# Softmax with Exp on ScalarE, q2 as 16-bit integers turned by DMA, and paired small work in a cross-attention and BitLinear FFN kernel

**Profile.** How to read it: one execution, slowest core, us unless ns; L and a number is a source line. 1 busy time by engine, 2 the same in 40 slices (tenths; PEclk the granted TensorE clock), 3 DMA queues, 4 the chain that set the end, 5 groups by cost and what they waited for, 6 DMA issues and landing times.

```text
span 534.7 us, 8259 instructions
## 1 busy us (share of the span) xinstructions
PE 448.5 (84%) x2468; PEld 240.2 (45%) x2468; DVE 487.3 (91%) x809; ACT 424.4 (79%) x494; POOL 424.1 (79%) x677
## 2 busy tenths in 40 slices
PE   0658797599889996999879997899699986986977
PEld 0536244444554454544444454445364443333443
DVE  3899799999999999999999999999999999978892
ACT  2622297869999997898978997899868898999963
POOL 0324664989999999899989997896889889999963
PEclk9955799579989998899999999999889998999799
DMA  8895630422230504123330523040410210001012
GB/s 341 288 323 203 251 112 25 153 79 59 62 118 21 177 13 147 59 67 113 98 99 20 179 79 118 21 162 17 137 42 28 92 40 20 23 19 39 20 41 80
DMA packets 27228, 53.27 MB, mean 100 GB/s; under 512 B 3752, under 2 KB 3760, under 8 KB 26416
## 3 DMA queue, kind: packets, MB, share of 16 engines
q1 hardware_dynamic: 27184, 52.74, 28.8%
HBM read 44.31 MB, written 8.39 MB: 99 GB/s over the span
## 4 chain that ended last, share of the span: by engine, by line
DVE 53%; issue 19%; POOL 13%; PE 7%; DMA 5%; SPq 1%; DVEq 0%; POOLq 0%
DVE am L878 7%; DVE hid L864 7%; DVE hid L873 6%; DVE den L826 5%; DVE xs L838 4%; DMA ctxT<-in_ctxT_dram 3%; DVE st L841 3%; POOL hid L686 3%; DVE am L847 3%; DVE st L803 3%; DVE xs L896 2%; DVE score L813 2%; DMA ctx<-in_ctx_dram 2%; PE acc L405 2%; DVE prob L829 1%
## 5 line engine op out<-in xcount | busy, mean ns | idle before, releaser
L405 PE MATMUL acc<-w2q,q2T 128*128 128x512 bf16 x512 | 125.2, 392 | 12.3 <-ACT q2T L529 11.8
L382 PE MATMUL z<-w1q,q1T 128*128 128x512 bf16 x512 | 125.0, 388 | 0.0
L504 ACT ACTIVATE hid<-z,zs 128x1024 f32<-128x1024 f32 x64 | 70.1, 1108 | 34.8 <-PE z L382 34.6
L873 DVE SCALAR_TENSOR_TENSOR hid<-hid,rstd,beta 128x2048 f32<-128x2048 f32 x32 | 81.0, 2532 | 2.6 <-POOL rstd L675 2.2
L405 PEld LDWEIGHTS acc<-w2q,q2T 128*128 128x128 bf16 x512 | 49.6, 101 | 69.9 <-issue 17.5
L686 POOL TENSOR_SCALAR hid<-hid,kq 128x1024 f32<-128x1024 f32 x64 | 75.6, 1184 | 5.7 <-DVE kq L889 5.7
L382 PEld LDWEIGHTS z<-w1q,q1T 128*128 128x128 bf16 x512 | 45.5, 99 | 75.2 <-issue 31.3
L864 DVE SCALAR_TENSOR_TENSOR hid<-hid,nmu,gain 128x2048 f32<-128x2048 f32 x32 | 78.4, 2450 | 0.0
L529 ACT ACTIVATE q2T<-z,c_less 128x1024 bf16<-128x1024 f16 x64 | 69.7, 1102 | 7.9 <-PE z L393 7.9
L878 DVE TENSOR_REDUCE am<-hid 128x1 f32<-128x2048 f32 x32 | 72.6, 2268 | 0.0
L637 POOL TENSOR_TENSOR xs<-xs,b2bc 128x512 f32<-128x512 f32 x32 | 64.2, 2017 | 2.7 <-DMA b2bc<-in_b_dram 2.7
(11 more groups left out here) (99 smaller groups left out, 819.5 us busy)
## 6 DMA issues: line engine op xcount, KB each, us to landing
xs<-in_x_dram SPq DMA_DIRECT2D x32, 256.0 KB, 3.9
ctx<-in_ctx_dram SPq DMA_DIRECT2D x32, 256.0 KB, 4.1
xT<-in_xT_dram SPq DMA_DIRECT2D x32, 256.0 KB, 2.7
ctxT<-in_ctxT_dram SPq DMA_DIRECT2D x32, 256.0 KB, 3.3
out_dram<-xs SPq DMA_DIRECT2D x32, 256.0 KB, 2.0
hid<-in_w1T_dram SPq DMA_DIRECT2D x4, 1024.0 KB, 7.7
hid<-in_w2T_dram SPq DMA_DIRECT2D x4, 1024.0 KB, 8.7
gain<-in_g_dram SPq DMA_DIRECT2D x1, 1024.0 KB, 8.8
```

What stands on the lines that cost most here:

```text
L382: mm = pe.matmul(z_ps[h][:, c * CH:(c + 1) * CH], q1T[:, t % 4, k * P:(k + 1) * P], w1q[:, k, f0:f0 + CH], start=False, stop=(k == DC - 1))
L405: mm = pe.matmul(acc[t % 2][:, :], q2T[:, t % 2, c * P:(c + 1) * P], w2q[:, c, :], start=(c == 0), stop=(c == FC - 1))
L504: act.activation(hid[:, t % HR, half(h)], z_ps[h][:, :], ACT.Silu, scale=zs[:, t:t + 1]).then_inc(s_silu[h], 1)
L873: dve.scalar_tensor_tensor(out=hh, in0=hh, scalar=rstd[:, t:t + 1], in1=beta[:, :], op0=ALU.mult, op1=ALU.add).then_inc(s_l, 1)
```

**Timings so far.**

- median of 3 runs: 537.47 us (535.94 to 539.46)
- profiled execution: 536.45 us, its span 534.7 us
- mean granted TensorE clock: 0.926
- busy: PE 448.5 (84%), DVE 487.3 (91%), ACT 424.4 (79%), POOL 424.1 (79%)

**Reference program.**

```python
y = layernorm(x)                                   # no gain
scores = (y @ ctx.T) / sqrt(512); scores = where(mask, scores, -1e30)
x = x + softmax(scores) @ ctx                      # ctx: 128 rows of 512 for each tile
h = layernorm(x)
h = silu(bitlinear(h, w1, b1))                     # 512 -> 2048
h = layernorm(gelu(h)) * ln_g + ln_b
out = x + bitlinear(h, w2, b2)                     # 2048 -> 512

def bitlinear(x, w, b):
    x = x * rsqrt(mean(x * x) + 1e-5)
    s = 127 / clip(max|x|, 1e-5);  xq = clip(round(x * s), -128, 127) / s
    r = 1 / clip(mean|w|, 1e-5);   wq = clip(round(w * r), -1, 1) / r
    return xq @ wq.T + b
```

**Modification.** ScalarE's Tanh and VectorE's three passes behind it become one Exp on ScalarE that also sums its row. The column sums are made for two tiles at once and have a buffer and an eviction of their own. q2 is written by GpSimd as 16-bit integers over the first quarter of its `hid` buffer, turned by one DMA of the Sync queue into `q2T`, and converted to bf16 in place by VectorE. GpSimd does four of its small steps for two tiles at once, and one negation goes. ctxT has four buffers instead of two. Every engine's list of operations is in a new order, with new offsets.

```diff
 # Sync
+            def load_xT(t):
+                wait(sp, s_score, t - 1)
+                sp.dma_start(xT[:, t % 2, :, :], xT_in[t, :, :, :]).then_inc(s_xT[t % 2], 16)
+            def load_ctxT(t):
+                wait(sp, s_score, t - 3)
+                wait(sp, s_csp, t // 2 - 1)
+                sp.dma_start(ctxT[:, t % 4, :, :], ctxT_in[t, :, :, :]).then_inc(s_ctxT[t % 4], 16)
+            def transpose_q2(t):
+                sp.wait_ge(s_q2, t + 1)
+                wait(sp, s_acc[1], t - 1)
+                sp.dma_start(q2T_of(t).bitcast(I16), q2_of(t), transpose=True).then_inc(s_q2Tp[t % 2], 16)
...
 # Sync, the order for four tiles
+            for g in range(NT // G + 5):
                 t = G * g
+                on(t - 5, transpose_q2)
                 on(t + 6, load_ctxT)
+                on(t + 7, load_ctxT)
+                on(t + 6, load_xT)
+                on(t + 8, load_ctxT)
+                if g + 2 < NT // G:
+                    load_mask(g + 2)
                 on(t - 7, store)
+                on(t + 7, load_xT)
+                on(t + 8, load_xT)
+                on(t + 5, load_ctx)
                 on(t - 6, store)
                 on(t + 9, load_x)
+                on(t + 6, load_ctx)
+                on(t + 7, load_ctx)
+                on(t + 9, load_ctxT)
+                on(t - 4, transpose_q2)
+                on(t - 5, store)
+                on(t - 3, transpose_q2)
...
 # TensorE
+            def column_sums(t):
...
+                for c in range(DC):
+                    mm = pe.matmul(csum_ps, ones[:, :], ctxT[:, t % 4:t % 4 + 2, c, :], start=(c == 0), stop=(c == DC - 1))
+                mm.then_inc(s_csp, 1)
             def turn_probs(t):
-                if t + 2 < NT:
-                    pe.wait_ge(s_ctxT[t % 2], landed(t + 2, 2))
-                    for c in range(DC):
-                        mm = pe.matmul(csum_ps, ones[:, :], ctxT[:, t % 2, c, :], start=(c == 0), stop=(c == DC - 1))
...
-            def transpose_q2(t, h):
-                wait(pe, s_silu[h], min(t + FIRST_BEFORE_TURN[h][t % G], NT - 1) + 1)
-                wait(pe, s_q2T[h], t)
-                pe.wait_ge(s_q2[h], t + 1)
-                q2 = q2_of(t)
-                for c in range(FC // 2):
-                    f0 = h * HALF + c * P
-                    mm = pe.transpose(t_ps[h][:, c * P:(c + 1) * P], q2[:, f0:f0 + P, 0], ident_h[:, :])
-                mm.then_inc(s_q2Tp[h], 1)
...
             def second_product(t, h):
-                pe.wait_ge(s_q2T[h], t + 1)
+                pe.wait_ge(s_q2T, t + 1)
 # ScalarE
-                act.activation(th[:, t % 2, :], score[:, t % 2, 0:P], ACT.Tanh, bias=nbias[:, t:t + 1],
-                               scale=rs1[:, t:t + 1]).then_inc(s_th, 1)
+                act.activation(prob[:, t % 4, :], score[:, t % 4, :], ACT.Exp, bias=nbias[:, t:t + 1],
+                               scale=rs1[:, t:t + 1], accum_out=psum_p[:, t:t + 1]).then_inc(s_prob, 1)
+                act.activation(csum[:, t // 2 % 2, :, :].rearrange("p a b -> p (a b)"), csum_ps, ACT.Copy).then_inc(s_csum, 1)
...
             def silu(t, h):
-                wait(act, s_q2Tp[h], t - HR + 1)
+                if t >= HR:
+                    act.wait_ge(s_q2Tp[t % 2], landed(t - HR, 2))
...
-            def copy_q2T(t, h):
-                act.wait_ge(s_q2Tp[h], t + 1)
-                wait(act, s_acc[h], t - 1)
-                act.activation(q2T[:, t % 2, half(h)], t_ps[h], ACT.Identity, bias=c_less[:, 0:1]).then_inc(s_q2T[h], 1)
 # GpSimd
             def centre_x1(t):
-                pool.tensor_scalar(nm2[:, t:t + 1], mv2[:, t, 0:1], -1.0, 0.0, ALU.mult, ALU.add).then_inc(s_pv2, 1)
...
             def gelu_rstd(t):
+                two = slice(t, t + 2)
+                pool.wait_ge(s_var, t + 2)
+                pool.tensor_scalar(ve[:, two], vsum[:, two], 1.0 / FF ** 3, EPS, ALU.mult, ALU.add).then_inc(s_ve, 1)
...
+            def round_q2(t):
                 pool.wait_ge(s_kq2, t + 1)
-                hh = hid[:, t % HR, half(h)]
-                pool.tensor_scalar(hh, hh, kq2[:, t:t + 1], MAGIC, ALU.mult, ALU.add).then_inc(s_q2[h], 1)
+                pool.tensor_scalar(q2_of(t), hid[:, t % HR, :], kq2[:, t:t + 1], 1.0, ALU.mult, ALU.mult).then_inc(s_q2, 1)
 # VectorE
-            def probabilities(t):
-
-                dve.wait_ge(s_th, t + 1)
-                dve.tensor_scalar(den[:, t % 2, 0:P], th[:, t % 2, :], -1.0, 1.0, ALU.mult, ALU.add).then_inc(s_den, 1)
-                dve.wait_ge(s_den, t + 1)
-                dve.reciprocal(den[:, t % 2, 0:P], den[:, t % 2, 0:P]).then_inc(s_rden, 1)
-                dve.wait_ge(s_rden, t + 1)
-                wait(dve, s_pTp, t - 1)
-                dve.tensor_scalar(prob[:, t % 2, :], den[:, t % 2, :], -0.5, 0.0, ALU.add, ALU.add,
-                                  accum_out=psum_p[:, t:t + 1]).then_inc(s_prob, 1)
+            def prob_sum(t):
                 dve.wait_ge(s_prob, t + 1)
                 dve.reciprocal(rsum[:, t:t + 1], psum_p[:, t:t + 1]).then_inc(s_rsum, 1)
...
+            def convert_q2T(t):
+                dve.wait_ge(s_q2Tp[t % 2], landed(t, 2))
+                dve.tensor_copy(q2T[:, t % 2, :], q2T[:, t % 2, :].bitcast(I16)).then_inc(s_q2T, 1)
```

More of the change, by code:

```diff
@@ L13 @@
 U8 = mybir.dt.uint8
+I16 = mybir.dt.int16
 AX_X = mybir.AxisListType.X
@@ L20 @@
 MASKED = 1e30
-FLOOR = 1e28
+FLOOR = 2.0 ** 93
 HALF_OFFSET = 1536.0
@@ L28 @@
 G = 4
[L32 to L39, removed]
+TURN_BEFORE_SUMS = (-2, -2)
+Q1_BEFORE_SUMS = (-5, -5)
+SUMS_BEFORE_TURN = (0, 1, 0, 1)
+SUMS_BEFORE_Q1 = (4, 3, 4, 3)
+Q1_BEFORE_TURN = (-3, -4, -4, -3)
+TURN_BEFORE_Q1 = (2, 2, 3, 3)
+READ_BEFORE_SCORES = (-3, -2, -2, -2)
+SCORES_BEFORE_READ = (1, 1, 2, 1)
+SQUARE_BEFORE_VARIANCE = (-3, -2, -3, -3)
+VARIANCE_BEFORE_SQUARE = (2, 2, 2, 1)
 def build(nc, x_in, xT_in, ctx_in, ctxT_in, mask_in, w1T_in, b1_in, g_in, b_in, w2T_in, b2_in, out):
@@ L95, in build @@
         xT = sb("xT", [P, 2, DC, P])
[L96 to L100, removed]
+        score = sb("score", [P, 4, P + 1])
+        prob = sb("prob", [P, 4, P + 1])
+        probT = sb("probT", [P, 2, P])
+        csum = sb("csum", [P, 2, 2, P])
         xc = sb("xc", [P, 3, D])
@@ L127, in build @@
         acc = [stack.enter_context(nc.psum_tensor(f"acc{i}", [P, CH], F32)) for i in range(2)]
-        t_ps = [z_ps[h][:, 0:CH].bitcast(F16) for h in range(2)]
         probT_ps = ba[:, 0:P]
-        csum_ps = ba[:, P:2 * P]
+        csum_ps = ba[:, 0:2 * P]
         q1T_ps = ba[:, 0:D // 2].bitcast(F16)
@@ L139, in build @@
         s_ctx = [sem(f"ctx_landed{i}") for i in range(2)]
-        s_ctxT = [sem(f"ctxT_landed{i}") for i in range(2)]
+        s_ctxT = [sem(f"ctxT_landed{i}") for i in range(4)]
         s_xT = [sem(f"xT_landed{i}") for i in range(2)]
@@ L179, in build @@
         s_silu = [sem(f"silu_ready{h}") for h in range(2)]
-        s_q2 = [sem(f"q2_ready{h}") for h in range(2)]
-        s_q2Tp = [sem(f"q2_transposed{h}") for h in range(2)]
-        s_q2T = [sem(f"q2T_ready{h}") for h in range(2)]
+        s_q2 = sem("q2_ready"); s_q2T = sem("q2T_ready")
+        s_q2Tp = [sem(f"q2_transposed{i}") for i in range(2)]
         s_acc = [sem(f"acc_ready{h}") for h in range(2)]
@@ L201, in q2_of, with q2T_of @@
         def q2_of(t):
-            return hid[:, t % HR, :].bitcast(F16).rearrange("p (n h) -> p n h", h=2)
+            return hid[:, t % HR, 0:HALF].bitcast(I16)
+        def q2T_of(t):
+            return q2T[:, t % 2, :].rearrange("p (c t) -> p c t", t=P)
         def half(h):
@@ L253, in lay_b1_rows @@
                     sp.dma_start(rows[r:r + 1, :], bpart[:, k, :]).then_inc(s_rows, 16)
+            load_w1(2)
+            load_w1(1)
             load_w1(3)
             load_w1(0)
-            load_b1()
[L259 to L263, removed]
+            load_ctxT(0)
+            load_mask(0)
+            load_x(0)
+            load_ctxT(1)
+            load_x(1)
+            load_x(2)
+            load_xT(0)
+            load_xT(1)
@@ L264, in _ @@
+            load_b1()
+            load_ctxT(2)
+            load_x(3)
+            load_w2(0)
+            load_x(4)
+            load_x(5)
+            load_xT(2)
+            load_mask(1)
             load_ctx(0)
-            load_x(2)
-            load_ctxT(0)
-            load_x(3)
+            load_ctxT(3)
+            load_b2()
+            load_xT(3)
             load_ctx(1)
-            load_ctxT(1)
-            load_x(4)
-            load_ctxT(2)
+            load_w2(2)
+            load_ctxT(4)
@@ L272, in _ @@
+            load_x(6)
+            load_xT(4)
+            load_ctx(2)
+            load_ctxT(5)
+            load_w2(3)
+            load_ctx(3)
+            load_xT(5)
             load_w2(1)
[L273 to L276, removed]
             lay_b1_rows()
-            load_w2(0)
-            load_x(6)
+            load_gain()
+            load_ctx(4)
             load_x(7)
-            load_ctxT(4)
```

(248 more changed lines are left out.)

333 lines of the change are left out of this document (49 added, 284 removed).

**Outcome.** Run time went down by 2.6%.

The changed kernel takes 524.07 us (median of 4 runs, 521.23 to 524.78) where the kernel before takes 537.41 us: a ratio of 0.974, 95% interval 0.969 to 0.979. That is 13.3 us faster, a little under half of the 28 us that were forecast. The profiled execution took 524.78 us, with a span of 522.5 us.

What follows compares the result with a forecast made beforehand. The prediction took VectorE to bound the kernel, busy 77.62 of 80 us. Net 1.05 us a tile gives 34 us over 32 tiles, cut to 28 by the ends and waits: 509 us, range 496 to 532.

Steps and rivals of the forecast that it cites:

- 28 us of 34: Whole kernel: 34 us net off VectorE over 32 tiles, of which filling, draining and new waits leave 28 us.
- half of its small pairs: GpSimd: small paired steps expected to halve, beside the 1.0 us negation, so GpSimd should not take VectorE's place; no separate size.
- VectorE's sum: VectorE, each tile: about 1.75 us of softmax work off, one 0.695 us copy back, net 1.05 us.
- the forecast's rows: VectorE, each tile: 0.357 + 0.954 + 0.289 + 0.083 us removed, 0.695 us for the nearest copy added.
- The turn by DMA: In-order DMA queue: if a 512 KB turn occupies it 18 us, the kernel takes about 650 us; no separate chance.
- Its 1.05 us a tile less: VectorE in the steady stretch: net work saved for each tile, from about 14.5 us a tile.
- 6 for waits and the ends: Filling, draining and waits on the new order: take part of the 34 us, leaving 28; less idle time may offset some.

**Why the forecast of 28 us met 13.**

The forecast said: VectorE sets the pace of the steady stretch; the change takes 1.75 us a tile of softmax work off it and gives back a conversion of about 0.70 us; no other engine takes its place; so 28 us of 34 show.

*The step that failed was GpSimd.* The forecast had it lose a negation of 1.0 us and half of its small pairs, and concluded that it would not take VectorE's place. It did not price what the negation's removal put in its stead: the centring pass of 128x512, an addition of the negated mean, became a subtraction of the mean, and on GpSimd that pass takes 2.00 us instead of 0.69. Over 32 tiles this is 42 us of work. The relief was mis-sized as well: the 1.0 us of the negation is a mean that holds its waiting, and at its shortest and in the median it takes 0.19 us, 6 us over 32 tiles (before, min/median/max in ns):

```profile
L625 POOL TENSOR_SCALAR nm<-mv x32: 188/192/2233, 32.4 to 459.1; 128x1 f32<-128x1 f32 x32
```

GpSimd's busy time rose from 424.1 to 434.9 us, it became busy 95% of each 80 us between 150 and 470 us, and VectorE idled 15.1 us there for one of its results, kappa. **The subtraction is the main cause of the small gain.** With `subtract` replaced by `add` and nothing else (the rows are then not centred), the kernel took 504.8 us, 0.947 of before, and the wait for kappa was 2.0 us; with negation and addition as before and all else new, 506.4 us, 0.950 of before, where the changed kernel has 0.974.

*VectorE's sum was near, but a part of its fall is something else.* Its busy time fell by 36.4 us (487.3 to 450.9). The three passes had 53.2 us of it over the span, and the conversion brought 24.3 us: a net of 28.9 us, where the forecast's rows give 32 without the gaps. Another 8.1 us are in two passes that the change does not touch, the gain and the offset of the second layer norm (159.4 us before, 151.3 after), which were held up less. The multiply-add was priced at 0.357 us, but takes 0.22 us in the median and 0.19 at its shortest; the mean holds waits too. That the gain does come from VectorE's work is shown: with three such passes put back on a scratch tile, and all else of the change kept but the subtraction, the kernel took 546.7 us, 2.9% more than the kernel before. The Trainium skill ("VectorE: DVE Perf Modes", section "The perf-mode tier table (the rule you actually need)") gives 693 ns for a copy of 2048 elements in bf16; this trace agrees, with 683 ns in the median for integers as the source.

*The turn by DMA did not set the pace.* It lands 4.3 us after its issue and occupies the Sync queue for 1.9 us, not 18; the 650 us that the forecast gave as its price did not come. It does lengthen the end: from the start of VectorE's last pass with the gain the span goes on for 34.3 us, 24.7 before, and TensorE waits 19.2 us there for the turned and converted q2, 7.3 before.

The pace of the tiles shows the shortfall too. VectorE's pass with the gain (start of the first and the last in us) before, in the changed kernel, and with the addition:

```profile
L864 DVE SCALAR_TENSOR_TENSOR hid<-hid,nmu,gain x32: 2332/2346/3364, 84.0 to 510.0; 128x2048 f32<-128x2048 f32 x32
```

```profile
L848 DVE SCALAR_TENSOR_TENSOR hid<-hid,nmu,gain x32: 2331/2343/2601, 79.9 to 488.2; 128x2048 f32<-128x2048 f32 x32
```

```profile
L848 DVE SCALAR_TENSOR_TENSOR hid<-hid,nmu,gain x32: 2330/2344/2626, 81.8 to 469.4; 128x2048 f32<-128x2048 f32 x32
```

That is 13.74, 13.17 and 12.50 us a tile (the forecast took some 14.5 for the kernel before). Its 1.05 us a tile less would have given 12.69.

*The ratio of 0.947 is met without the subtraction, in part by luck.* The forecast counted 56 us for the passes, 22 back for the conversion and 6 for waits and the ends. Put back, the passes cost some 42 us, and what is left of the change then costs some 16 us against the kernel before, not 28: two terms that missed in opposite directions. And with the addition the pace falls by 1.24 us a tile, more than the 1.05 of the forecast, while the longer end takes 9.4 us of that back.

*Why GpSimd had no room.* In the four stretches of 80 us between 150 and 470 us it was busy 86 to 91% before, which looks like room for an overrun. But while VectorE runs one of its two 2.34 us passes with two inputs from SBUF, a GpSimd instruction that has been started stands still (a one-column step of 0.19 us lasted 2.21 us beside one), and the conversion of 0.68 us does the same. An estimate from the timelines, for these 320 us: GpSimd's instructions, each at the shortest duration of its group, plus the time of those VectorE passes, also at their shortest, come to 311 us before, 328 in the changed kernel, 318 with the addition and 295 with the scratch passes beside it (26 gain passes of VectorE fall into these 320 us with the addition, 23 before). The sum goes over 320, so it counts some time twice; but it says that GpSimd was near its limit in the kernel before. So the subtraction by itself, put into the kernel before, made that kernel 3.7% slower (550.2 against 530.9 us), though VectorE was 97% busy there and GpSimd 91%.

*The new order and the pairs do not explain the shortfall.* Both are kept in the kernel with the addition, which took 504.8 us. Making kappa for each tile by itself again, which frees the first tile of a pair from waiting for the second, gave 534.4 us, 1.003 of before: slower than the pairs. Neither the order nor the other pairs were varied alone.

What stays open: why `subtract` is slower than `add` on GpSimd. The three softmax passes cost some 41 to 42 us when put back, where their rows sum to 56 us; VectorE's busy time rose by 46.7 us with them, and the estimate above has GpSimd close behind VectorE once they are gone, but no run separates the two. They cost about the same with the subtraction, where the first of them also had to wait for GpSimd (0.55 us in the mean against 0.35): the engines do not simply take turns as the slower one, they hold each other up. TensorE's mean granted clock was 0.902 in the changed kernel, 0.926 before and 0.918 with the addition; TensorE is busy 68 to 73 of each 80 us in the changed kernel, and no run tells what the clock costs.

**What to carry to other kernels.**

When a diff drops an instruction, look at what the next one has become: an operation with another name is a new row and has no price until one is found or measured. An engine that waits for a shared port shows as busy, so judge its room by the minimum durations of its instructions and the passes that lock it out, not by its busy share, and take no mean duration as the work that goes when an instruction goes. Where two engines hold each other up, a pass that one of them loses or gains moves both.

**What the runs showed of the hardware.**

- On GpSimd, a tensor_scalar pass over 128x512 f32 with (add, mult) takes 0.692 us and with (subtract, mult) 2.002 us, the same operands in both. A negated scalar and an addition cost 0.19 us more at the least and 1.31 us less.
- A GpSimd instruction that starts during VectorE's scalar_tensor_tensor over 128x2048 f32 ends only after it: 0.19 us became 2.21 us, 2.00 us became 4.51 us. The conversion of 128x2048 integers to bf16 on VectorE has the same effect (0.27 us became 0.79 us); a tensor_reduce over 128x2048 does not keep GpSimd's instructions from ending.
- It goes the other way as well: a VectorE tensor_scalar over 128x128 f32 that starts during GpSimd's pass over 128x2048 ends with it, 0.19 us became 1.50 us.
- GpSimd's pass from f32 to 16-bit integers over 2048 columns with (mult, mult) takes 1.97 us; the passes from f32 to f32 over 1024 columns with (mult, add) that it replaces take 1.12 us each. Operation and length differ too, so the price of the conversion alone is not shown.
- A DMA that turns 128x2048 elements of 2 bytes from SBUF to SBUF lands in 4.3 us, and issuing it occupies the Sync queue for 1.9 us (1.3 to 3.3).
